# Requesting the first query and key weights behind tile 0 instead of tile 2 in the opening of a transformer layer

### What is the reference?

```python
x = x + _layernorm(attn(_layernorm(x), Wq, bq, Wk, bk, Wv, bv, Wo, bo))   # 16 heads of 64, causal
x = x + _layernorm(ffn(_layernorm(x), w_gate, w_up, w_down))              # hidden 3072, silu(gate) * up
...
q = _split_heads(X @ Wq + bq)
k = _split_heads(X @ Wk + bk)
v = _split_heads(X @ Wv + bv)
```

### What does the change do?

In GpSimd's loop over the 16 tiles of the opening, the request for the query and key weights of pair 0 (`wqk_load(0)`) is issued after the `rsigma` of tile 0. Before, it was issued after that of tile 2. The order of GpSimd's requests among themselves stays, and nothing else is changed.

```diff
@@ pool_prog @@
                 g.wait_ge(m_xn, j - 3)
             step(g.tensor_copy(mx1[:, j:j + 1], mean_at(j)))
             rsigma(j, lncell(j, 1), var_at(j), mean_at(j), EPS, lncell(j, 2), m_rs)
-            if j == 2:
+            if j == 0:
                 wqk_load(0)
             if 3 <= j < 11:
                 v_ones(j + 5)
```

### What did one profiled run look like?

How to read it: one execution, slowest core, us unless ns; L and a number is a source line. 1 busy time by engine, 2 the same in 40 slices (tenths; PEclk the granted TensorE clock), 3 DMA queues, 4 the chain that set the end, 5 groups by cost and what they waited for, 6 DMA issues and landing times.

```text
span 1037.4 us, 16738 instructions; the slowest of 8 cores (1031.1 to 1037.4 us)
## 1 busy us (share of the span) xinstructions
PE 952.5 (92%) x4792; PEld 405.0 (39%) x4792; DVE 538.3 (52%) x963; ACT 549.6 (53%) x706; POOL 315.3 (30%) x481
## 2 busy tenths in 40 slices
PE   3899999999998989789899899999999889999996
PEld 1443333333333333223344434444444334444442
DVE  3644353535343445337566577888888652322222
ACT  3667777777788888966554524444444331101010
POOL 4542121212111212204555324544554442101010
PEclk9999999999999999979899999999999989999998
DMA  9624212020232131620655602223322219332321
GB/s 241 192 42 73 42 24 42 22 43 22 46 60 42 33 53 33 187 60 12 206 188 128 137 5 42 41 42 51 52 41 42 41 25 188 133 114 90 114 90 61
DMA packets 36215, 80.29 MB, mean 77 GB/s; under 512 B 12896, under 2 KB 13024, under 8 KB 35872
## 3 DMA queue, kind: packets, MB, share of 16 engines
q0 software_dynamic: 11728, 35.66, 19.8%
q1 hardware_dynamic: 23968, 43.40, 12.8%
q10 hardware_dynamic: 432, 0.17, 0.1%
HBM read 89.43 MB, written 17.04 MB: 103 GB/s over the span
## 4 chain that ended last, share of the span: by engine, by line
PE 77%; issue 7%; ACT 5%; DVE 4%; DMA 4%; POOL 2%; ACTq 0%; DVEq 0%; SPq 0%; POOLq 0%
PE ps L766 22%; PE ps L784 16%; PE ps L682 10%; PE ps L578 9%; PE ps L662 6%; PE ps L566 4%; ACT s_p L885 4%; PE ps L719 4%; PE ps L747 2%; PE ps L741 2%; DMA s_x<-x 2%; DMA den<-s_oab 1%; DMA s_wqk<-wqk 1%; PE ps L618 1%; DVE s_small L962 1%
## 5 line engine op out<-in xcount | busy, mean ns | idle before, releaser
L885 ACT ACTIVATE s_p<-ps,s_small 128x1024 bf16<-128x1024 f32 (+1 forms) x320 | 296.5, 987 | 86.6 <-PE ps L662 84.3
L784 PE MATMUL ps<-s_wd,s_h 128*128 128x512 bf16 x768 | 165.9, 379 | 0.0
L682 PE MATMUL ps<-s_p,s_v 128*128 128x512 bf16 (+3 forms) x640 | 149.0, 356 | 7.9 <-DVE s_oab L1080 5.5
L578 PE MATMUL ps<-s_xt,s_wqk 128*128 128x512 bf16 x512 | 128.2, 379 | 1.7 <-DMA s_wqk<-wqk 1.7
L662 PE MATMUL ps<-s_q,s_k 64*128 64x512 bf16 (+3 forms) x640 | 97.0, 354 | 22.1 <-ACT s_p L885 20.7
L784 PEld LDWEIGHTS ps<-s_wd,s_h 128*128 128x128 bf16 x768 | 75.1, 98 | 90.6
L1353 POOL TENSOR_TENSOR s_m<-s_m,s_m 128x512 f32<-128x512 f32 x40 | 56.4, 1409 | 144.6 <-ACT s_m L935 144.6
L950 ACT ACTIVATE s_xy<-s_xy,s_small 128x1024 f32<-128x1024 f32 x16 | 18.4, 1150 | 148.7 <-POOL s_small L1205 148.7
L1200 POOL TENSOR_SCALAR s_small<-s_small 128x1 f32<-128x1 f32 x48 | 23.2, 484 | 220.0 <-DVE s_small L965 217.4
L1218 POOL TENSOR_TENSOR s_q<-s_q 128x512 bf16<-128x512 bf16 x32 | 33.5, 1047 | 174.5 <-DVE s_q L1057 173.8
L682 PEld LDWEIGHTS ps<-s_p,s_v 128*128 128x128 bf16 x640 | 51.4, 98 | 88.4 <-issue 58.4
(11 more groups left out here) (105 smaller groups left out, 1274.2 us busy)
## 6 DMA issues: line engine op xcount, KB each, us to landing
s_wr<-wgu POOLq DMA_DIRECT2D x20, 512.0 KB, 5.3
s_r<-inv SPq DMA_DIRECT2D x64, 128.0 KB, 3.2
s_xy<-x SPq DMA_DIRECT2D x16, 512.0 KB, 4.2
y<-s_xy SPq DMA_DIRECT2D x16, 512.0 KB, 2.9
s_x<-x SPq DMA_DIRECT2D x12, 512.0 KB, 16.0
s_wd<-wd POOLq DMA_DIRECT2D x24, 256.0 KB, 10.4
s_wqk<-wqk POOLq DMA_DIRECT2D x8, 512.0 KB, 7.3
s_xb<-x POOLq DMA_DIRECT2D x8, 512.0 KB, 5.9
```

Source lines behind the costliest of these rows:

```text
L578: m = pe.matmul(bank(b), wqk_at(c, w)[:, 128 * kc:128 * (kc + 1)], xt(si, kc, 0, 512), start=(kc == 0), stop=(kc == ND - 1))
L682: m = pe.matmul(bank(4 + i)[:, off:512], v_at(kt, c)[:, 64 * i:64 * i + 128], p_at(u)[:, 512 * i:512 * i + w], start=(u in GROUP_BEGIN), s ...
L784: m = pe.matmul(bank(2 * (j % 4) + h), h_at(hc, 128 * j, 128), s_wdt[hc][:, 512 * h:512 * (h + 1)], start=(hc == 0), stop=(hc == NHC - 1), ...
L885: act.activation(dst, src, AF.Exp, bias=nB[:, c:c + 1], scale=QSCALE).then_inc(m_ex, 1)
```

### How long did it take before?

| | us |
|---|---|
| median of 3 runs | 1038.47 |
| lowest and highest | 1036.43, 1039.49 |
| the profiled execution's own time | 1038.98 |
| span of its slowest core | 1037.4 |
| spans of all cores | 1031.1 to 1037.4 |
| TensorE busy in the span | 952.5 (92%) |

### Did it help?

Run time stayed within half a per cent, up by 0.2%.

| | before | after |
|---|---|---|
| median of 17 runs each, us | 1037.98 | 1040.22 |
| mean span of the 8 cores in the profiled execution, us | 1034.0 | 1035.0 |
| first query product, mean of the cores, us | 32.72 | 34.10 |
| first scores of attention, mean of the cores, us | 75.88 | 77.26 |
| from first scores to the end, mean of the cores, us | 958.1 | 957.8 |

The kernel became slower: ratio 1.002, 95% interval 1.0012 to 1.0028, some 2 us.

The account below looks back on a forecast made before the run. Transfers bound the opening, TensorE the rest. Late x would move the query product from 33.29 to 35.0 us, 1.7 us lost; the likeliest loss was put at 1.2 us, giving 1039.7 us, range 1036.6 to 1042.3.

Parts of the forecast that it names:

- At most the 1.70 us wait comes back: TensorE's last long wait in the opening, for pair 0's weights: the change takes away at most its 1.70 us.
- The transfer takes the x tiles' share of the DMA engines: Opening, q0 and q1: 0.52 MB of weights run from 17.8 to 24.3 us, where q1 brings only 0.84 MB.
- The two rates: DMA queues while q0 is busy: q1 (x) at 0.13 MB/us, q0 (weights) at 0.08 MB/us.
- the empty queue behind 17.8 us: q0 empty before the change, q1 moving 1.33 MB in 4.0 us; the weights were to fill that stretch.
- The predicted landing of tiles 3 and 4: Opening's x tiles: about 23.1 and 27.1 us, where their stats had begun at 20.18 and 23.21.
- the sum of 1.7 us at the query product: Tile 4 at 27.1, normalisation 31.1, copy done 33.3, tile 3's values 1.7 us: product at 35.0 instead of 33.29.
- The figure taken in the end, 1.2 us: Whole kernel: likeliest loss, set below the 1.7 us because the rates may be kinder than estimated.
- Tile 4's normalisation precedes the copy of tile 3: ScalarE works in order: tile 4's normalisation, 4.0 us after its stats began, comes before the copy of tile 3's transposes.
- A microsecond from the lower clock: TensorE in the opening: running at the lower clock somewhat longer could add a microsecond.
- What is lost at the query product passes to the end: After the opening TensorE runs nearly without a gap, so a shift there reaches the end almost whole.

### Why was the prediction right?

**The main cause.** The early request makes the transfer of pair 0's query and key weights compete with the tiles of x, which the same DMA engines bring. Tiles 3 and 4 arrive about 3 us later, and ScalarE, whose program has the normalisation of tile 4 ahead of the copy of tile 3's transposes, holds that copy back, and with it TensorE. With the same early transfer put into unused columns, so that nothing waited for it, the kernel was as slow (first query product at 34.10 us, as with the change, 32.72 before; means of the cores). With the change kept and only tile 3's copy moved ahead of tile 4's normalisation, the product started at 32.92 us and the kernel was back at the time of before (ratio 1.0004, 0.9994 to 1.0014).

**"At most the 1.70 us wait comes back": right.** That was the wait for the weights on the slowest core. With the load left late but put into unused columns, so that nothing waited for it, the query product moved 1.49 us forward (mean of the cores) and the median 1.3 us. The change did remove that wait: on core 1 the weights landed at 22.7 us or sooner and were first used at 34.27.

**"The transfer takes the x tiles' share of the DMA engines": right, with wrong times and rates for it.** The prediction let the weights wait behind the value weights until 17.8 us and then run for 6.5 us, at 0.08 MB/us beside 0.13 MB/us of x. They began before that and were nearly through by 21.8: in 13.2 to 17.8 us the weights' queue moved 0.50 MB instead of 0.19 on core 1, and in 17.8 to 21.8 another 0.25. x lost 0.96 MB over both, at 0.33 MB/us 2.9 us.

The two rates were means over 9 to 17.8 us, a stretch that isn't of one piece. These are the queues of core 1 before the change in 9 to 15 us and in 15 to 17.8 us, then those of the changed kernel in 15 to 17.8 us (packets, MB, share of the 16 engines; q1 is x, q0 the weights):

```profile
q0 software_dynamic: 89, 0.66, 72.9%
q1 hardware_dynamic: 94, 0.39, 25.1%
...
q1 hardware_dynamic: 209, 0.75, 81.2%
q0 software_dynamic: 13, 0.04, 10.6%
...
q0 software_dynamic: 80, 0.32, 69.8%
q1 hardware_dynamic: 87, 0.30, 32.4%
```

Nearly all of the value weights had moved by 15 us, though TensorE could use them only at 17.7, and from then on x had the engines almost to itself. This, and not the empty queue behind 17.8 us, is where the early weights first took from x. They moved at 0.11 MB/us (0.32 MB in 2.8 us) and not at 0.08, so that the overlap was shorter than the forecast one. The predicted landing of tiles 3 and 4, 23.1 and 27.1 us, met statistics that began at 22.93 and 26.14 on core 1: late by 2.75 and 2.93 us where 2.9 and 3.9 were forecast. So the sum of 1.7 us at the query product was too large: 0.98 us on core 1, for which it was made, and 1.38 in the mean. The figure taken in the end, 1.2 us, was that sum cut by judgement, and that it lies so near is in part luck; the medians of the whole kernel moved by 2.2 us, further than either.

While both queues have work, the x queue moves a third of what it moves alone. On another core, 3, the changed kernel's queues in 18 to 20.5 us read (packets, MB, share of the engines' time):

```profile
q0 software_dynamic: 69, 0.27, 59.3%
q1 hardware_dynamic: 76, 0.28, 39.3%
```

That is 0.11 MB/us for x; before the change, x alone had 0.33 on the same core (0.83 MB in 19 to 21.5 us). The Trainium skill's page "DMA: Bandwidth & Descriptors", section "Queues, rings and completion order", says that each DMA engine takes turns between the queues that have work for it, a packet at a time. The nearly equal numbers of packets, 69 and 76, agree with that. A packet of the weights, which are turned from float32 into bf16 on the way, took longer, 0.34 us of one engine against 0.21 (59.3% and 39.3% of 16 engines' 2.5 us, over the packets), so that nearly equal turns gave the weights 59% of the time. That the conversion is the reason, no run here shows.

**"Tile 4's normalisation precedes the copy of tile 3": right, and the step that carries the loss.** The prediction took 4.0 us from the start of tile 4's statistics to its normalisation, and on core 1 that held: 26.14 to 30.16. The order on ScalarE turned lateness of a tile that TensorE didn't need yet into a wait of 1.73 us for a tile that had long been transposed. The kernel with the load left late and nothing waiting for it has its query product at 31.23 us (mean of the cores); against it the lateness of the others can be split. In the kernel before, 1.5 us go to the wait for the weights. In the changed kernel the product is 2.9 us late, and 1.2 of these went with the copy moved ahead of tile 4's normalisation. Of the 1.7 us that stayed, 0.5 are the lower clock, at which three cores of the kernel with the copy ahead made the values of tiles 2 and 3 (5.0 to 5.1 us for 16 products, 3.61 on the other five). What is left, about 1.2 us, is put down to tile 3, which was as late as in the changed kernel; no run removes its lateness alone. The late x cost 2.9 to save 1.5.

**"A microsecond from the lower clock": hardly in the changed kernel, but real.** There the eight products of tile 3's values took 1.89 us on the seven cores where they stand by themselves in the timeline. Tile 2's values ran at the lower level on three cores (granted clock 0.50; 3.54 and 3.06 us for the eight products on two of them), but the copy of tile 3 was done at nearly the same moment as they were, so that this cost nothing on two of the cores and, by an estimate from the times of core 2, about 0.2 us on the third. With the request issued behind tile 1 instead of tile 0, TensorE idled for up to 5 us ahead of tile 3's values; on the core with the longest wait, 4.95 us, the granted clock then read 0.50, the lower level, and the eight products took 3.57 us. There the whole kernel took 1041.67 us, slower still than the change. As shown above, the lower clock also took 0.5 us in the mean where the copy was moved ahead.

**"What is lost at the query product passes to the end": right.** The two kernels whose load nobody reads, requested early and late, lie 2.87 us apart at the first query product (34.10 and 31.23 us) and 3.2 us, known to about 0.5, in the mean span of their cores over all executions. For the change itself, the cores took 958.1 us from the first scores to the end before and 957.8 after, mean of one profile each. The measured 2.2 us of the medians is more than the 1.38 us at the first scores; single profiles can't settle that part, since the time behind the first scores differs by up to 1.5 us among the six profiled kernels, and the interval (1.2 to 2.9 us) holds both.

### What carries over to other kernels?

While the DMA engines are full, an earlier request creates no time: it chooses who is late. Before a load is moved forward, read from the trace which transfers would share the engines with it, when their consumers need them, and what an engine with a fixed order does behind the first late one. Here a load that TensorE could first have used at 31.6 us (core 1, before) was made to compete with tiles that VectorE was waiting for at 20 and 23 us. Where such a wait can't be avoided, look at the in-order engine: moving one copy ahead of one normalisation brought back 1.18 of the 1.38 us at the query product, and the whole kernel could no longer be told from the one before.

A rate that is read for a sum should come from a stretch in which the same queues were busy throughout. The mean over 9 to 17.8 us mixed 6 us of contention with 2.8 us of almost none.

### What did the runs show of the hardware?

A float32 load cast to bf16 on its way took more of the DMA engines than the bytes it wrote tell: in the same 2.5 us it moved 0.27 MB with 59.3% of the engines' time, the x loads 0.28 MB with 39.3%.

Between the request and the first data of these weights several microseconds passed, even with their queue empty. Before the change the request began between 20.9 and 22.6 us, by core, and the first packet moved 3.5 to 4.5 us later. With the change it was issued at 9.0 to 11.3 us, and in the kernel that requests behind tile 1 instead of tile 0 at 12.3 to 13.8, 2.6 us later in the mean. There, on core 4, requested at 13.5 us, the weights' queue stood nearly still in 16 to 18 us (11 packets, beside 160 of x) and moved 19 packets in 18 to 19. So the weights let tile 3 nearly through (its statistics ended at 22.18 us in the mean, against 24.29), but not tile 4 (27.47 against 27.34).

The granted clock fell behind idle time of TensorE: 4.95 us of it ahead of eight 128x512 products were followed by a granted clock of 0.50, and they took 3.57 us where they take 1.89 at the upper level.
